# W1 scaled and transposed once, kept in DRAM, and loaded back for the second half of the rows

**Profile.** One profiled execution on the slowest core, in us unless ns is written; L12 is line 12 of the kernel. 1 busy time (PEld: TensorE's weight loads), 2 busy tenths in 40 slices (PEclk: granted clock), 3 DMA queues, 4 the chain that ended last, 5 costly groups with the idle time before them and its releaser, 6 DMA issues.

```text
span 769.6 us, 17059 instructions
## 1 busy us (share of the span) xinstructions
PE 722.4 (94%) x6404; PEld 711.1 (92%) x6404; DVE 528.7 (69%) x744; ACT 451.2 (59%) x678; POOL 444.1 (58%) x330
## 2 busy tenths in 40 slices
PE   2999799999999989999989999999999998999992
PEld 1999799999999989999989999999999998989992
DVE  3579876585567877777667757658556786777772
ACT  1555356456777657575755645645677664656662
POOL 1877587887994151606067778788799315160200
PEclk9999999999999999999999999999999999999997
DMA  9998839779242898989999998977924287898587
GB/s 319 282 294 304 266 137 319 240 250 315 62 133 81 264 311 290 324 293 318 396 382 319 327 399 249 328 230 251 315 63 127 68 297 251 288 312 303 202 337 305
DMA packets 153611, 202.98 MB, mean 264 GB/s; under 512 B 4496, under 2 KB 137168, under 8 KB 137168
## 3 DMA queue, kind: packets, MB, share of 16 engines
q1 hardware_dynamic: 144096, 134.95, 55.0%
q10 hardware_dynamic: 9456, 67.21, 22.1%
HBM read 135.04 MB, written 67.11 MB: 263 GB/s over the span
## 4 chain that ended last, share of the span: by engine, by line
PE 71%; DMA 15%; DVE 7%; issue 2%; POOL 2%; SPq 1%; ACT 1%; POOLq 0%; ACTq 0%; DVEq 0%
PE bank L337 25%; PE bank L351 21%; PE bank L293 12%; PE bank L310 11%; DMA raw<-L_rec_W 10%; DMA slot<-r_x 3%; DVE raw L579 3%; PE bank L320 2%; DMA out<-slot 2%; POOL raw L251 1%; DVE h L570 1%; DVE t2p L683 1%; SPq L208 0%; SPq L181 0%; ACT spread L455 0%
## 5 line engine op out<-in xcount | busy, mean ns | idle before, releaser
L260 POOL COPY packed<-slot 128x512 f32<-128x512 f32 x256 | 316.8, 1252 | 116.0 <-PE bank L293 70.9
L337 PE MATMUL bank<-turned,wt 128*128 128x128 f32 x2048 | 272.0, 276 | 3.5 <-DVE h L570 2.7
L442 ACT ACTIVATE wt<-bank 128x512 f32<-128x512 f32 x256 | 152.0, 597 | 176.4 <-PE bank L310 171.3
L337 PEld LDWEIGHTS bank<-turned,wt 128*128 128x128 f32 x2048 | 249.6, 192 | 4.7 <-issue 3.0
L351 PE MATMUL bank<-wt,h 128*128 128x128 f32 x2048 | 247.0, 275 | 0.0
L351 PEld LDWEIGHTS bank<-wt,h 128*128 128x128 f32 x2048 | 237.7, 192 | 1.6
L251 POOL TENSOR_TENSOR raw<-raw,s2t 128x1024 f32<-128x1024 f32 x64 | 121.0, 1901 | 163.2 <-DMA raw<-L_rec_W 163.2
L570 DVE TENSOR_TENSOR h<-bank,h 128x512 f32<-128x512 f32 x192 | 131.4, 690 | 107.0 <-PE bank L337 107.0
L615 DVE TENSOR_TENSOR slot<-bank,spread 128x512 f32<-128x512 f32 x224 | 154.7, 692 | 65.2 <-PE bank L351 64.9
L437 ACT ACTIVATE turned<-bank 128x512 f32<-128x512 f32 x256 | 152.1, 594 | 74.1 <-PE bank L293 74.0
L310 PE MATMUL bank<-ident,raw 128*128 128x128 f32 x1024 | 156.6, 276 | 15.5 <-POOL raw L251 9.8
(11 more groups left out here) (45 smaller groups left out, 53.3 us busy)
## 6 DMA issues: line engine op xcount, KB each, us to landing
slot<-r_x SPq DMA_DIRECT2D x64, 1024.0 KB, 8.5
raw<-L_rec_W SPq DMA_DIRECT2D x128, 512.0 KB, 7.1
out<-slot ACTq DMA_DIRECT2D x56, 1024.0 KB, 7.5
out<-spread ACTq DMA_DIRECT2D x8, 1024.0 KB, 8.5
spread<-L_rec_b SPq DMA_DIRECT2D x4, 32.0 KB, 6.1
spread<-L_rec_g SPq DMA_DIRECT2D x4, 32.0 KB, 5.8
spread<-L_rec_be SPq DMA_DIRECT2D x4, 32.0 KB, 5.1
spread<-L_rec_m SPq DMA_DIRECT2D x4, 32.0 KB, 4.7
```

Of the source, the lines that this page charges most:

```text
L260: nc.gpsimd.tensor_copy(packed_of(half, j, t, g)[:, :, :], x_tile(half, t)[:, :, g * GC:(g + 1) * GC].rearrange("p d c -> p c d")).then_in ...
L337: mm = nc.tensor.matmul(mm_bank[g % MM_BANKS][:, c * P:(c + 1) * P], wt_c[:, g * GC + c, :], turned[g % 2][:, c, :], start=True, stop=True)
L442: nc.scalar.activation(wt[:, g * BANK:(g + 1) * BANK], banks[g % len(banks)][:, :], ACT.Copy).then_inc(prep_copied, 1)
```

**Starting point.**

| | before |
|---|---|
| time, median of 3 (lowest to highest) | 772.49 us (770.08 to 773.46) |
| profiled execution: time, span | 771.45 us, 769.6 us |
| TensorE matmuls, busy | 722.4 us (94%) |
| VectorE, ScalarE, GpSimd, busy | 528.7, 451.2, 444.1 us |
| transfers, mean | 264 GB/s |

**Computes.**

```python
# x (512, 512, 64), W1 (64, 128, 512), W2 (64, 512, 128)
h = jnp.einsum('bdc,cid->bci', x, W1) + b1[None]
h = (h - m1[None]) * (g1[None] * jax.lax.rsqrt(v1 + EPS)[None]) + be1[None]
h = jax.nn.relu(h)
y = jnp.einsum('bci,cdi->bcd', h, W2) + b2[None]
y = (y - m2[None]) * (g2[None] * jax.lax.rsqrt(v2 + EPS)[None]) + be2[None]
return jax.nn.sigmoid(jnp.transpose(y, (0, 2, 1)))
```

**Change tried.** In the first half each quarter of `wt` (a piece: 16 channels) is stored, once scaled, transposed and copied, to a tensor in DRAM, `w1t`, laid out as `wt` is. In the second half nothing of W1 is loaded, scaled, transposed or copied: SyncE's queue loads the pieces from `w1t` straight into `wt`, each after the last product that read its place. The first eight groups of the second half, which were prepared during the last output tile of the first, go the same way. The first four lots of W2 in the second half are asked for earlier, ahead of the last chunk's pieces.

```diff
-    LEAD = (LOT, RAW * LOT)
+    LEAD = LOT
+    SPAN = GROUPS // PIECES
+        w1t = nc.dram_tensor("w1t", [P, CHUNKS * C * P], fp32, kind="Internal").ap()
...
+        def piece(p):
+            return slice(p * SPAN * BANK, (p + 1) * SPAN * BANK)
+
+        def scratch(j, p):
+            return w1t[:, bass.ds(j * C * P + p * SPAN * BANK, SPAN * BANK)]
...
+            def load_w1t(j, p):
+
+                if j == 0:
+                    sp.wait_ge(w1t_stored[p], 16 * CHUNKS)
+                    sp.wait_ge(group_made, products(0, 1, LAST_J, LAST_T, (p + 1) * SPAN - 1))
+                else:
+                    sp.wait_ge(group_made, products(1, 0, j - 1, LAST_T, (p + 1) * SPAN - 1))
+                sp.dma_start(wt[:, piece(p)], scratch(j, p)).then_inc(w1t_loaded[p], 16)
...
+            for p in range(PIECES):
+
+                sp.wait_ge(stored[LAST_T][p], stores(0, LAST_J - 1, LAST_T))
+                load_x(1, 0, 0, p)
+            for p in range(PIECES):
+                load_w1t(0, p)
+
+                sp.wait_ge(stored[0][p], stores(0, LAST_J, 0))
+                load_x(1, 0, LAST_T, p)
+
+            for j in range(LAST_J):
+                sp.wait_ge(x_packed, turns(1, j, 0, LAST_G))
+                for p in range(PIECES):
+                    load_x(1, j + 1, 0, p)
+                if j == LAST_J - 1:
                     for q in range(RAW):
+                        load_lot(1, 1, 0, q)
+                for p in range(PIECES):
+                    load_w1t(j + 1, p)
+                sp.wait_ge(x_packed, turns(1, j, LAST_T, LAST_G))
+                for p in range(PIECES):
+                    load_x(1, j + 1, LAST_T, p)
...
-                if half < HALVES - 1:
-                    for q in range(lead_lots(half + 1)):
-                        scale_lot(half + 1, 0, 0, q, s1t[:, q * LOT * GC:(q + 1) * LOT * GC])
...
-                    if t == 0:
+                    if t == 0 and half == 0:
                         pe.wait_ge(prep_copied, items(half, 0, j, g))
+                    elif t == 0 and g % SPAN == 0:
+                        pe.wait_ge(w1t_loaded[g // SPAN], 16 * j + 16)
...
                     squeeze_tile(half, j, LAST_T, lambda: turn(half, j + 1, 0, 0),
-                                 lambda g: prep(half, 0, j + 1, g, prep_bank1))
+                                 (lambda g: prep(0, 0, j + 1, g, prep_bank1)) if half == 0 else nothing)
...
                 def first_of_next_half(g):
-                    if half < HALVES - 1 and g < LEAD[half + 1]:
-                        prep(half + 1, 0, 0, g, prep_bank2)
...
             def copy_prep(half, phase, j, g, banks):
                 act.wait_ge(prep_made, items(half, phase, j, g))
+                first = type(j) is int and j == 0
+                if half == 0 and g % SPAN == 0 and first == (phase == 1):
+
+                    act.wait_ge(w1t_stored[g // SPAN], 16 * (j if phase == 0 else CHUNKS))
                 nc.scalar.activation(wt[:, g * BANK:(g + 1) * BANK], banks[g % len(banks)][:, :],
                                      ACT.Copy).then_inc(prep_copied, 1)
+
+            def store_w1t(j, g):
+
+                if g % SPAN == SPAN - 1:
+                    act.wait_ge(prep_copied, items(0, 0, j, g))
+                    act.dma_start(scratch(j, g // SPAN), wt[:, piece(g // SPAN)]).then_inc(w1t_stored[g // SPAN], 16)
...
                     def next_of_phase1(g):
-                        act.wait_ge(group_made, products(half, 0, j, LAST_T, g))
-                        copy_prep(half, 0, j + 1, g, prep_bank1)
+                        if half == 0:
+                            act.wait_ge(group_made, products(half, 0, j, LAST_T, g))
+                            copy_prep(half, 0, j + 1, g, prep_bank1)
+                            store_w1t(j + 1, g)
...
                 def rest_of_first(g):
-                    if LEAD[half] <= g + AHEAD < GROUPS:
+                    if half == 0 and LEAD <= g + AHEAD < GROUPS:
                         copy_prep(half, 0, 0, g + AHEAD, prep_bank0)
+                        store_w1t(0, g + AHEAD)
...
-                if t == 0 and g == LAST_G:
-                    scale1(half, j + 1, 0)
-                if t == LAST_T and g % LOT == 0 and g // LOT + 1 < LOTS:
-                    scale1(half, j + 1, g // LOT + 1)
+                if half == 0 and t == 0 and g == LAST_G:
+                    scale1(j + 1, 0)
+                if half == 0 and t == LAST_T and g % LOT == 0 and g // LOT + 1 < LOTS:
+                    scale1(j + 1, g // LOT + 1)
```

More of the change, by code:

```diff
@@ L48, in squeeze_expand_gate_kernel @@
     MM_BANKS = 4
+    SPAN = GROUPS // PIECES
+    assert HALVES == 2
     PACKED = 3
@@ L117, in squeeze_expand_gate_kernel @@
         spread_copied = sem("spread_copied")
+        w1t_stored = [sem(f"w1t_stored{p}") for p in range(PIECES)]
+        w1t_loaded = [sem(f"w1t_loaded{p}") for p in range(PIECES)]
         group_made = sem("group_made")
@@ L148, in items @@
         def items(half, phase, j, g):
-            return GROUPS * j + (N_ITEMS * (2 * half + phase) + g + 1)
+            return GROUPS * j + (N_ITEMS * (half + phase) + g + 1)
         def lots(half, phase, j, q):
[L154 to L162, removed]
+            return LOTS * j + (N_ITEMS // LOT * (half + phase) + q + 1)
         def scaled2(half, k, q):
-            return LOTS * k + CHUNKS * LOTS * half + sum(lead_lots(n) for n in range(half + 1)) + q + 1
+            return LOTS * k + CHUNKS * LOTS * half + q + 1
         def spreads(half, j, g):
             return GROUPS * j + (N_ITEMS * half + g + 1)
+        def piece(p):
+            return slice(p * SPAN * BANK, (p + 1) * SPAN * BANK)
+        def scratch(j, p):
+            return w1t[:, bass.ds(j * C * P + p * SPAN * BANK, SPAN * BANK)]
         layer1, layer2 = (b1, g1, be1, m1, v1), (b2, g2, be2, m2, v2)
@@ L211, in _ @@
             assert PIECES == CHUNKS
-            for half in range(HALVES):
-                for j in range(LAST_J):
-                    for q in range(RAW):
[L217 to L228, removed]
-                if half < HALVES - 1:
[L231 to L237, removed]
+            def load_w1t(j, p):
[5 more added lines that the diff above has]
+                sp.dma_start(wt[:, piece(p)], scratch(j, p)).then_inc(w1t_loaded[p], 16)
@@ new lines, in _ @@
+            for j in range(LAST_J):
+                for q in range(RAW):
+                    load_lot(0, 0, j + 1, q)
+                sp.wait_ge(x_packed, turns(0, j, 0, LAST_G))
+                for p in range(PIECES):
+                    load_x(0, j + 1, 0, p)
+                    load_lot(0, 0, j + 1, RAW + p)
+                sp.wait_ge(x_packed, turns(0, j, LAST_T, LAST_G))
+                for p in range(PIECES):
+                    load_x(0, j + 1, LAST_T, p)
+            for k in range(CHUNKS):
+                for q in range(LOTS):
+                    load_lot(0, 1, k, q)
@@ L240, in _ @@
+            for q in range(RAW, LOTS):
+                load_lot(1, 1, 0, q)
+            for k in range(1, CHUNKS):
+                for q in range(LOTS):
+                    load_lot(1, 1, k, q)
         @block.gpsimd
@@ L247, in scale_lot @@
             def scale_lot(half, phase, j, q, scales):
-                use = (LOTS // RAW) * (CHUNKS * (2 * half + phase)) + q // RAW + 1
+                use = (LOTS // RAW) * (CHUNKS * (half + phase)) + q // RAW + 1
                 pool.wait_ge(raw_loaded[q % RAW], (16 * LOTS // RAW) * j + 16 * use)
@@ L302, in prep @@
                         pe.wait_ge(raw_scaled, scaled2(half, j, q))
-                    elif type(j) is int and j == 0 and q < lead_lots(half):
-                        pe.wait_ge(raw_scaled, scaled2(half - 1, CHUNKS, q))
                     else:
-                        pe.wait_ge(w1_scaled, scaled1(half, j, q))
+                        pe.wait_ge(w1_scaled, lots(0, 0, j, q))
                 if type(j) is not int or items(half, phase, j, g) > len(banks):
@@ L364, in _ @@
             nc.tensor.transpose(mm_bank[0][:, C:2 * C], shift1, ident[0:R1, 0:R1]).then_inc(bn_turned, 1)
-            for g in range(LEAD[0]):
+            for g in range(LEAD):
                 prep(0, 0, 0, g, prep_bank0)
@@ L412, in first_of_next_half @@
                 def first_of_next_half(g):
-                    if half < HALVES - 1 and g < LEAD[half + 1]:
-                        prep(half + 1, 0, 0, g, prep_bank2)
                     if half < HALVES - 1 and g == LAST_G - 1:
-                        pe.wait_ge(prep_copied, items(half + 1, 0, 0, LEAD[half + 1] - 1))
+                        pe.wait_ge(prep_copied, items(half, 1, LAST_J, LAST_G))
                         pe.wait_ge(spread_copied, spreads(half, LAST_J, LAST_G))
@@ L541, in first_of_next_half @@
                 def first_of_next_half(g):
-                    if half < HALVES - 1 and g < LEAD[half + 1]:
-                        act.wait_ge(group_made, products(half, 1, LAST_J, LAST_T, g))
```

(13 more changed lines are left out.)

**After the run.** New time over old: 0.9943, so faster.

| | before | after |
|---|---|---|
| time, median of 22 (lowest to highest) | 773.21 us (769.28 to 778.31) | 768.79 us (764.19 to 775.88) |
| ratio to before, 95% interval | | 0.9943 (0.9921 to 0.9965) |
| span of the profiled execution | 769.6 us | 762.9 us |

The change makes the kernel 0.6% faster (0.35 to 0.79%), 4.4 us by the medians, where 16 us were forecast. The time lies in the range that was given; the size of the gain does not hold.

What follows compares the result with a forecast made beforehand. TensorE was taken to set the pace in the second half's phase 1, while the first half pays for added stores. 772 - 32 + 16 = 756 us, 8 in 10 between 741 and 771.

Steps and rivals of the forecast that it cites:

- forecast 32 us less: Second half: 28 us of TensorE work and 8 us of a load stall saved, 4 us charged for the single buffer.
- The pace: Second half's phase 1: TensorE leads, 1.77 us a group with W1's transposes, 1.33 without; 64 groups save 28 us.
- The 8 us for a W1 stall: Second half: of an 11.0 us stall on a W1 load at 434 us, 8 us were taken as gone.
- Eight of the 64 groups: Second half's first eight groups, prepared in the first half's last output tile: counted as saved, 8 x 0.44 = 3.5 us.
- 4 us for the single buffer of `wt`: Second half, mostly at the change of halves: pieces are fetched only after the last product's read; 4 us charged.
- forecast 16 us more: First half: the added stores cost 9 us for excess transfer time and 7 us for delayed loads.
- 42 us of all engines: First half: storing four chunks, 16.8 MB, at 395 GB/s wants about 42 us of all transfer engines.
- 33 us of idle transfer time: First half, up to 192 us: transfer engines were busy 0.83 of the time, leaving 33 us idle.
- the excess of 9 us: First half: 9 us charged for the stores' 42 us exceeding the 33 us of idle transfer time.
- 7 us on top for delayed loads: First half: 7 us charged for stores that delay the loads of x and W1.
- strongest way to the other side: Nearly all 42 us of stores on the first half's path, second half wins about 30: about 784 us; slower had 0.10.

**Why the forecast of 756 us was too low.**

**What decided the outcome.** The second half got 20 us faster and the first half 20 us slower. With the second half's loads alone, out of W1's own bytes and without any stores, the kernel took 751.95 us against 771.52 before (19.6 less); with the stores alone 791.35 (19.8 more); with both 768.79 against 773.21. The stores cost because of where their transfers fall. Moved by some 20 us (5 to 28 by their issue), from the second tile of the chunk before into the first tile of their own chunk, those of chunks 1 to 3 gave back 8 us (760.27 us), and with chunk 0's left out as well the kernel took 752.55 us. Stores of a sixteenth of the bytes, issued and waited for in the same places, cost nothing that shows (750.81 us).

**Second half: forecast 32 us less, 20 measured.** The pace was read rightly: 1.77 us a group with W1's transposes, 1.33 without, and the kernel after runs at 1.33. Two terms of the sum failed.

*The 8 us for a W1 stall were no stall.* The chain of waits of the kernel before has a piece of 11.04 us, "DMA raw<-L_rec_W", at 434.28 us, and the prediction took it for time in which TensorE stood. The window of TensorE over that stretch (length, busy us (instructions), granted clock, DMA share, GB/s) and its timeline (start us, us, operation, idle time before) show otherwise:

```profile
434.00:446.00 12.00, 12.00 (x111) 1.00 1.02 347
```

```profile
445.12 1.06 PE L337 MATMUL bank<-turned,wt 128*128 128x128 f32 x8
446.62 0.66 PE L310 MATMUL bank<-ident,raw 128*128 128x128 f32 x4 [0.44 <-DVE raw L579]
```

TensorE was busy for 12.00 of 12.00 us, and only behind that came 0.44 us of idle time. A chain follows back whatever ended last at each step. Here a transfer won by 0.44 us, and for its whole length it stood in the chain beside TensorE's own 11 us. Taking the transfer away can give back the 0.44 us, not the 11.

*Eight of the 64 groups were off the path.* The kernel before prepared them in the last output tile of the first half. But the second half's first pack waits for an x tile whose slot is free only when the outputs of the chunk before have been stored. The chain of the kernel after over that stretch:

```profile
382.01 14.80 DMA out<-slot
396.83 11.58 DMA slot<-r_x
408.46 1.04 POOL packed L288
```

In the kernel before the same two transfers stand there, 14.89 us from 364.45 and 11.95 from 379.36. So the stretch from the first output group to the second half's first pack is 152.8 us before and 151.3 after. With 32 transposes put back into that tile it stayed 151.5 us, and TensorE's idle time ahead of the first pack's transpose shrank from 4.44 to 1.05 us: the work fits into a wait for x. The 3.5 us counted for these groups were not to be had; 56 groups at 0.44 us, 24.6 us, were.

*What came back, about as charged.* Between first and last pack of the second half the time fell from 203.95 to 183.5 us, 20.4 us, and not by 24.6 (windows as above, before, then after):

```profile
391.35:595.30 203.95, 201.40 (x1809) 1.00 0.79 267
408.50:592.00 183.50, 178.97 (x1585) 0.98 0.80 309
```

TensorE's busy time fell by 22.4 us: at the change of halves part of its work ran at a lower clock. Its idle time grew by 2.0 us. The prediction had charged 4 us for the single buffer of `wt`, mostly at the change of halves, and such a wait is there:

```profile
421.07 1.13 PE L362 MATMUL bank<-turned,wt 128*128 128x128 f32 x8 [1.35 <-ACT turned L460]
```

The profile puts these 1.35 us down to ScalarE's copy, but that had ended at 420.36 us. The second piece of `wt`, which this product is the first to read, landed at 420.98 by the trace's record of landings. The half's first product likewise starts 0.09 us after the first piece landed (413.29 to 413.38), and both do so in the other five runs of the changed kernel. Where the 32 transposes were put back, TensorE idled 1.79 and 1.94 us for these two pieces, 3.7 us. In later chunks no product idles for a piece.

A gap that the prediction did not name came with x. GpSimd's timeline after the change:

```profile
478.91 8.23 POOL L288 COPY packed<-slot 128x512 f32<-128x512 f32 x8 [4.58 <-DMA slot<-r_x]
```

It let TensorE idle for 1.95 us. SyncE's timeline shows why x came late (start us, us):

```profile
442.18 16.29 SPq L223 DMA_DIRECT2D wt<-w1t  x4
458.51 17.59 SPq L184 DMA_DIRECT2D slot<-r_x  x8
```

x of the next tile stands in the queue behind four loads into `wt`, each of which waits for a product.

**First half: forecast 16 us more, 18.6 to 20 measured.** The size was nearly right, in part by luck, as the reason was right only in part. The volume was forecast well: 16.8 MB were to take 42 us of all engines, and up to 250 us the output queue took 16.4% of them, 41 us. But the prediction set this against 33 us of idle transfer time, as if the excess of 9 us were what costs, with 7 us on top for delayed loads. Idle time can only be used where it lies. It lay in the first tile of chunks 1 and 2 (engines 0.32 busy from 88 to 112 us before), while the stores were issued in the second tile (0.98 busy from 112 to 144). With three chunks stored in the first tiles and chunk 0 not at all, 12.6 MB, about 32 us of all engines, cost almost nothing: the first output group came at 239.8 us, against 238.6 before. With chunk 0 stored at the start as well it came at 249.1 us, and 8.9 of these 10.5 us were lost while only chunk 0's stores had been issued. So what costs is no excess over the half, but stores in a full stretch.

All loads and stores share the same engines. Up to 250 us an x load of 1 MB took 11.6 us from issue to landing instead of 7.9, a lot of weights 9.7 instead of 7.1 (medians). TensorE's waits for scaled W1 grew from 4.0 to 16.9 us up to 260 us. Of the 18.6 us up to the first output group 10.65 are idle time of TensorE, and by 7.95 the same work took longer, mostly because its clock fell behind such waits. The 7 us charged for delayed loads was thus the term that was too small, and the 9 us for the excess match no loss that the runs show. The Trainium skill, "DMA: Bandwidth & Descriptors", section "Queues, rings and completion order", says that the queues of SyncE and ScalarE are rings on the same 16 engines and that each engine takes turns between them. The longer landing times agree with the sharing; no row here shows in which order the engines took turns.

**The sum.** With the terms as measured, 772 - 20.4 + 18.6 = 770 us; 768.8 was measured. The prediction's strongest way to the other side, nearly all 42 us of the stores on the path, did not come.

**What to carry to other kernels.**

A long transfer in a chain of waits is worth only the idle time of the engine that it released, not its length: read the engine's busy time in that stretch before counting it. Idle transfer time is no reserve as a sum; look at which stretch is idle, and issue added transfers there, as moving the same stores by 20 us gave back 8 us here. Work taken out of a stretch that waits for a transfer buys nothing, as 32 transposes put back into it showed: TensorE's idle time there shrank and the kernel got no longer.

**What the hardware showed beyond that.**

TensorE's clock fell where the stores made it wait. In the kernel before, the granted clock is 1.00 from 0 to 576 us. After, it is 0.69 from 40 to 48 us, 0.79 from 88 to 96 and from 192 to 200, means of stretches at 2.4 and at 1.2 GHz, each with idle time of TensorE in it or right ahead of it. At the change of halves GpSimd's first pack let TensorE idle for 4.44 us, and the next eight products took 1.71 us instead of 0.89; from 404 to 420 us the clock was 0.79 and TensorE busy for 11.19 us:

```profile
404.00:420.00 16.00, 11.19 (x75) 0.79 1.01 425
```

With the 32 idle transposes put back ahead of it, TensorE waited 1.05 us there and the clock stayed up:

```profile
404.00:420.00 16.00, 13.15 (x117) 1.00 1.01 427
```

The Trainium skill, "TensorE: Matmul & The Clock Gate", Part 1, describes this gate with the same two levels; the rows agree. With the transposes the kernel did not gain from it: TensorE idled 3.7 us for the first two pieces of `wt` instead. In the first half the clock stood at 1.2 GHz for 13.6 us in all (43.0 to 49.8, 90.8 to 94.2 and 193.2 to 196.6 us), and TensorE was busy for 11.81 of them. At 2.4 GHz that work would take half as long, so about 5.9 us of the 7.95 of longer work up to the first output group are the clock's, as an estimate. Not every such wait brings it down: before, TensorE idled 2.75 us from 84.7 us on and the clock stayed at 1.00; in the run with the loads alone it idled 2.74 us from 85.9 us on and the clock was 0.79 from 88 to 96 us.

Loads in short rows hold the engines longer. In the records of the kernel before, a packet of 512 bytes took 30.2 ns on its engine on average and one of 8 KB on the same queue 334 ns, which makes 271 and 392 GB/s over 16 engines. By these means, as an estimate, 16.8 MB of W1 in rows of 512 bytes want about 62 us of all engines, and the same bytes out of `w1t` about 43.
